# Layer 4's attention: every adapter head in fp32 on TensorE instead of three in four split into fp16 parts

## What was changed

Every adapter head becomes unsplit. Its exponential is written once, in fp32, to one of six buffers, and goes to TensorE as fp32 weights against fp32 values; VectorE's subtraction and the second exponential are no longer there. A head's two halves of queries are issued in two consecutive rounds of the loop, and its values come nine rounds behind rather than ten. For the main branch ScalarE makes the fp16 high part of every second unit rather than of every fourth, GpSimd that of the others. `act_casts`, `low_part` and the exponential below are the callers of the counts. The memory of the split values is now that of the fp32 values of three heads in four.

```diff
@@ -137,14 +137,12 @@
 P4_BUFS = 3
 HL_BUFS = 4
 P4T_BUFS = 6
-PA_BUFS = 2
-AHL_BUFS = 4
+PA_BUFS = 6
 CTX_BANKS = (0, 1, 2, 0, 1, 2, 0, 2)
 CTX_GAPS = {3: (7, 8)}
 VALUE_LAG = 5
 ADAPTER_LAG = 7
-LOW_LAG = 9
-ADAPTER_VALUE_LAG = 10
+ADAPTER_VALUE_LAG = 9
 ADAPTER_HEADS = (0, 2, 1, 3)
 AMAX = 256.0
 
@@ -301,16 +299,22 @@
         p4_hl = [c_hi[:, 0, :], c_hi[:, 1, :], c_lo[:, 0, :], c_lo[:, 1, :]]
         p4_t = [xt_hi[:, 0, :], xt_hi[:, 1, :], xt_lo[:, 0, :], xt_lo[:, 1, :], ag[:, 15 * T:16 * T],
                 sel[:, 4 * T:5 * T]]
-        pa_t = [sel[:, n * T:(n + 1) * T].bitcast(F32) for n in range(PA_BUFS)]
+        pa_t = [sel[:, n * T:(n + 1) * T].bitcast(F32) for n in range(3)] + \
+               [part("cwt"), part("hid_hi"), part("hid_lo")]
         q2_t = [sel[:, 3 * T + n * 2 * P:3 * T + (n + 1) * 2 * P] for n in range(2)]
-        pa_hl = [sel[:, 2 * T:3 * T], cwt[:, :], hid_hi[:, :, :].rearrange("p a c -> p (a c)"),
-                 hid_lo[:, :, :].rearrange("p a c -> p (a c)")]
         ln_ps = sb("ln_ps", [P, 1])
         VC = L4_DIM + 1
         v9 = part("v9").bitcast(F16).rearrange("p (a t c) -> p a t c", a=2, t=NT)
-        av_w = part("av_w").rearrange("p (t c) -> p t c", t=NT)
-        NSPLIT = L4_GROUPS * (HPG - 1)
-        ahl = region[:, 2 * R:2 * R + NT * NSPLIT * VC].bitcast(F16).rearrange("p (a t c) -> p a t c", a=2, t=NT)
+        av_1 = part("av_w").rearrange("p (t c) -> p t c", t=NT)
+        av_3 = region[:, 2 * R:2 * R + NT * L4_GROUPS * (HPG - 1) * VC].rearrange("p (t c) -> p t c", t=NT)
+
+        def adapter_value(t, g, head):
+
+            if head == HPG - 1:
+                return av_1[:, t, g * VC:(g + 1) * VC]
+            c = (g * (HPG - 1) + head) * VC
+            return av_3[:, t, c:c + VC]
+
         mask_sb = ffbuf[:, 0:2 * T].rearrange("p (b q k) -> p b q k", b=B, q=2)
         masked = ffbuf[:, 2 * T:3 * T].rearrange("p (s h k) -> p s h k", s=2, h=2)
         amax_f = small[:, 7, 8:16].rearrange("p (t h) -> p t h", t=2)
@@ -541,14 +543,6 @@
                         (("staged", "pool", "tp", "te") if l == 2 else ()):
                 G[l, name] = sem(f"g{l}_{name}")
 
-        def whole(k):
-
-            return k % HPG == HPG - 1
-
-        def n_split(k):
-
-            return k // HPG * (HPG - 1) + min(k % HPG, HPG - 1)
-
         def fp8_bank(i, k):
 
             return i // 4 * 4 + 2 * k + i % 4 // 2
@@ -559,11 +553,11 @@
 
         def act_casts(n):
 
-            return n % 4 == 3
-
-        def n_whole(k):
-
-            return k // HPG
+            return n % 2 == 1
+
+        def n_act_casts(n):
+
+            return n // 2
 
         def expert_of(l, blk):
 
@@ -965,14 +959,10 @@
                     w = avn.rearrange("p t (g c) -> p (t g) c", c=HPG * L4_DIM)
                     last = (HPG - 1) * L4_DIM
                     part = w[:, :, 0:last].rearrange("p k (h d) -> p k h d", d=L4_DIM)
-                    hl = [ahl[:, a_, :, :].rearrange("p t (g h c) -> p (t g) h c", h=HPG - 1, c=VC)[:, :, :, 0:L4_DIM]
-                          for a_ in range(2)]
-                    nc.gpsimd.tensor_copy(av_w[:, :, :].rearrange("p t (g c) -> p (t g) c", c=VC)[:, :, 0:L4_DIM],
+                    nc.gpsimd.tensor_copy(av_1[:, :, :].rearrange("p t (g c) -> p (t g) c", c=VC)[:, :, 0:L4_DIM],
                                           w[:, :, last:last + L4_DIM])
-                    nc.gpsimd.tensor_copy(hl[0], part).then_inc(a4_piece, 1)
-                    n_pieces[0] += 1
-                    pool.wait_ge(a4_piece, n_pieces[0])
-                    nc.gpsimd.tensor_tensor(hl[1], part, hl[0], ALU.subtract).then_inc(a4_vst, 1)
+                    nc.gpsimd.tensor_copy(av_3[:, :, :].rearrange("p t (g h c) -> p (t g) h c", h=HPG - 1, c=VC)[:, :, :, 0:L4_DIM],
+                                          part).then_inc(a4_vst, 1)
 
                 def low_part(n):
                     hl, p = p4_hl[n % HL_BUFS], p4[n % P4_BUFS].rearrange("p h k -> p (h k)")
@@ -980,10 +970,10 @@
                     if n >= HL_BUFS:
                         pool.wait_ge(land4[n % HL_BUFS], stored1(n % HL_BUFS) + 16 * (n // HL_BUFS))
                     if act_casts(n):
-                        pool.wait_ge(a4_hia, n // 4 + 1)
+                        pool.wait_ge(a4_hia, n_act_casts(n) + 1)
                     else:
                         nc.gpsimd.tensor_copy(hl[:, 0:HALF], p).then_inc(a4_hi, 1)
-                        pool.wait_ge(a4_hi, n + 1 - n // 4)
+                        pool.wait_ge(a4_hi, n + 1 - n_act_casts(n))
                     nc.gpsimd.tensor_tensor(hl[:, HALF:2 * HALF], p, hl[:, 0:HALF], ALU.subtract).then_inc(a4_lo, 1)
 
                 def adapter_maximum(m):
@@ -1599,10 +1589,8 @@
                         pe.wait_ge(a4_ready, 4)
                     if kt == 0 and k % HPG == 0:
                         pe.wait_ge(a4_q2t[m % 2], 16 * (m // 2 + 1))
-                    if kt == 0 and k > 1 and whole(k - 2):
-                        pe.wait_ge(a4_aexp, n_whole(k - 2) + 1)
-                    elif kt == 0 and k > 1:
-                        pe.wait_ge(a4_alo, n_split(k - 2) + 1)
+                    if kt == 0 and k > 1:
+                        pe.wait_ge(a4_aexp, k - 1)
                     j = 2 * b + kt
                     return nc.tensor.matmul(bank[4 + k % 2][:, kt * S:(kt + 1) * S], turned[s][2][r:r + 32, j * P:(j + 1) * P],
                                             q2_t[m % 2][r:r + 32, :], start=True, stop=True, skip_group_check=True)
@@ -1611,30 +1599,15 @@
 
                     m, head = k // HPG, ADAPTER_HEADS[k % HPG]
                     g, b = m // B, m % B
-                    vw = slice(g * VC, (g + 1) * VC)
-                    v = slice((g * (HPG - 1) + head) * VC, (g * (HPG - 1) + head + 1) * VC)
-                    if whole(k):
-                        pe.wait_ge(a4_aexp, n_whole(k) + 1)
-                    else:
-                        pe.wait_ge(a4_alo, n_split(k) + 1)
+                    pe.wait_ge(a4_aexp, k + 1)
                     for qt in parts:
                         i = 2 * b + qt
                         c = ((NT // 2 + i % (NT // 2)) * HPG + head) * VC
                         o = bank[6 + b // 2][:, c:c + VC]
-                        if whole(k):
-                            for kt in range(2):
-                                w = kt * S + qt * P
-                                mm = nc.tensor.matmul(o, pa_t[n_whole(k) % PA_BUFS][:, w:w + P],
-                                                      av_w[:, 2 * b + kt, vw], start=(kt == 0), stop=(kt == 1),
-                                                      skip_group_check=True)
-                        else:
-                            hl = pa_hl[n_split(k) % AHL_BUFS]
-                            pairs = []
-                            for kt in range(2):
-                                w = kt * S + qt * P
-                                pairs.append((hl[:, w:w + P], hl[:, HALF + w:HALF + w + P],
-                                              ahl[:, 0, 2 * b + kt, v], ahl[:, 1, 2 * b + kt, v]))
-                            mm = mm3(o, pairs)
+                        for kt in range(2):
+                            w = kt * S + qt * P
+                            mm = nc.tensor.matmul(o, pa_t[k % PA_BUFS][:, w:w + P], adapter_value(2 * b + kt, g, head),
+                                                  start=(kt == 0), stop=(kt == 1), skip_group_check=True)
                     if parts[-1] == 1:
                         mm.then_inc(a4_apv, 1)
 
@@ -1645,10 +1618,10 @@
                     if 0 <= n - VALUE_LAG < L4_ALL:
                         values(n - VALUE_LAG)
                     k = n - ADAPTER_VALUE_LAG
-                    if k > 0 and whole(k - 1):
+                    if 0 < k <= L4_ALL:
                         adapter_values(k - 1, (1,))
                     if 0 <= k < L4_ALL:
-                        adapter_values(k, (0,) if whole(k) else (0, 1))
+                        adapter_values(k, (0,))
                 output_projection(4, "l4o")
 
             def fp8_gemm():
@@ -1919,19 +1892,10 @@
 
                 def adapter_exponential(k):
                     act.wait_ge(a4_as, k + 1)
-                    if whole(k):
-                        j = n_whole(k)
-                        if j >= PA_BUFS:
-                            act.wait_ge(a4_apv, k + 1 - PA_BUFS * HPG)
-                        nc.scalar.activation(pa_t[j % PA_BUFS], bank[4 + k % 2][:, :], ACT.Exp, scale=1.0 / KS
-                                             ).then_inc(a4_aexp, 1)
-                    else:
-                        j = n_split(k)
-                        if k >= AHL_BUFS + 1:
-                            act.wait_ge(a4_apv, k - AHL_BUFS)
-                        nc.scalar.activation(pa_hl[j % AHL_BUFS][:, 0:HALF], bank[4 + k % 2][:, :], ACT.Exp, scale=1.0 / KS)
```

(24 more changed lines are left out.)

## The computation

```python
def split_heads(x, length):
    return x.reshape(bsz, length, n_heads, head_dim).transpose(0, 2, 1, 3)
q = split_heads(hidden_states @ Wq, q_len)
k = split_heads(hidden_states @ Wk, q_len)
v = split_heads(hidden_states @ Wv, q_len)
...
scores = jnp.einsum('bhqd,bhkd->bhqk', q, k) * inv_sqrt_d
scores = scores + attention_mask
w = jax.nn.softmax(scores.astype(jnp.float32), axis=-1).astype(q.dtype)
attn_output = jnp.einsum('bhqk,bhkd->bhqd', w, v)
a_k = split_heads(adapter @ Wk, adapter_len)
a_v = split_heads(adapter @ Wv, adapter_len)
a_scores = jnp.einsum('bhqd,bhkd->bhqk', q, a_k) * inv_sqrt_d
a_scores = jnp.tanh(gate) * jax.nn.softmax(a_scores.astype(jnp.float32), axis=-1).astype(q.dtype)
attn_output = attn_output + jnp.einsum('bhqk,bhkd->bhqd', a_scores, a_v)
return attn_output.transpose(0, 2, 1, 3).reshape(bsz, q_len, hid) @ Wo
```

## Where the time went without the edit

| | before |
|---|---|
| time, median of 3 runs (lowest to highest) | 1369.23 us (1365.61 to 1371.32) |
| span of the profiled execution | 1367.2 us |
| TensorE matmul busy | 1083.8 us (79%), 11431 instructions |
| TensorE weight loads busy | 709.4 us (52%) |
| VectorE busy | 1081.2 us (79%), 2447 instructions |
| ScalarE busy | 760.6 us (56%), 1506 instructions |
| GpSimd busy | 740.3 us (54%), 831 instructions |

### One profiled run, no edit

The page is one execution under the profiler, slowest core; times in us unless marked ns, Lnnn a source line. Parts: engine busy times, 40 slices in busy tenths (PEclk is TensorE's granted clock), DMA queues, the critical chain, the costliest instruction groups (busy, mean ns, idle before and its releaser), DMA issues.

```text
span 1367.2 us, 30738 instructions
## 1 busy us (share of the span) xinstructions
PE 1083.8 (79%) x11431; PEld 709.4 (52%) x11431; DVE 1081.2 (79%) x2447; ACT 760.6 (56%) x1506; POOL 740.3 (54%) x831
## 2 busy tenths in 40 slices
PE   5830799971699889658998558878888899996998
PEld 3520699951333223537876425555555655653565
DVE  7889577666999999688985798888889576669784
ACT  4437333331698898324443369989999442334432
POOL 5797677755101500023343379889888738671361
PEclk9955899995655555769999855555555599997999
DMA  9952355542499999327962258899899411110000
GB/s 354 404 223 89 101 129 124 130 132 66 73 183 170 175 187 179 87 55 192 227 199 83 56 102 147 156 150 152 147 150 150 89 43 47 59 47 23 24 24 31
DMA packets 401923, 176.33 MB, mean 129 GB/s; under 512 B 364912, under 2 KB 383600, under 8 KB 399344
## 3 DMA queue, kind: packets, MB, share of 16 engines
q1 hardware_dynamic: 395680, 158.80, 51.1%
q0 software_dynamic: 4800, 13.11, 3.3%
q10 hardware_dynamic: 1296, 2.48, 0.6%
HBM read 63.04 MB, written 22.81 MB: 63 GB/s over the span
## 4 chain that ended last, share of the span: by engine, by line
PE 39%; DVE 30%; POOL 9%; ACT 7%; DMA 7%; issue 6%; SPq 2%; ACTq 0%; POOLq 0%; DVEq 0%
PE s_all L1082 24%; DVE small L2572 8%; PE bank L1082 4%; POOL ffbuf L855 2%; PE s_all L1492 2%; POOL c_hi L987 2%; DVE small L2575 2%; DMA xt_hi<-c_lo 2%; PE s_all L1089 2%; PE s_all L1300 1%; POOL c_lo L987 1%; POOL c_hi L985 1%; PE bank L1300 1%; PE bank L1627 1%; ACT arena L1742 1%
## 5 line engine op out<-in xcount | busy, mean ns | idle before, releaser
L1082 PE MATMUL s_all<-xt_hi,arena 128*96 128x128 f16 (+2 forms) x1448 | 201.2, 276 | 11.3 <-DVE xt_lo L2070 5.4
L1889 ACT ACTIVATE arena<-s_all,small 128x1024 int16<-128x1024 f32 x128 | 154.1, 1204 | 19.6 <-DVE small L2575 10.1
L2572 DVE TENSOR_REDUCE small<-s_all 128x1 f32<-128x1024 f32 x128 | 155.5, 1215 | 7.3 <-PE s_all L1492 7.3
L1492 PE MATMUL s_all<-arena 32*128 32x512 f16 x256 | 130.2, 611 | 9.4 <-ACT arena L1889 4.5
L1082 PEld LDWEIGHTS s_all<-xt_hi,arena 128*128 128x128 f16 (+1 forms) x1448 | 104.5, 106 | 61.7 <-DVE xt_lo L2070 6.1
L880 POOL DMA_INDIRECT arena<-rows,slot_misc x24 | 26.2, 1093 | 184.3 <-DVE slot_misc L2216 172.0
L1089 PE MATMUL s_all<-zeros 128*128 128x512 f16 x124 | 40.1, 490 | 105.4 <-DVE moments L2055 57.1
L775 POOL TENSOR_TENSOR arena<-arena,ws_col 128x768 f16<-128x768 f32 (+1 forms) x36 | 50.4, 1399 | 134.7 <-PE bank L1082 120.1
L1082 PEld LDWEIGHTS bank<-arena 128*128 128x128 f16 x2088 | 100.3, 105 | 38.6 <-issue 14.7
L1082 PE MATMUL bank<-arena 128*128 128x9 f16 (+1 forms) x2088 | 114.5, 191 | 7.2 <-DVE arena L2420 3.3
L1557 PE MATMUL s_all<-arena 32*128 32x256 f16 x512 | 91.6, 399 | 35.7 <-DVE small L2652 32.5
(11 more groups left out here) (403 smaller groups left out, 2821.2 us busy)
## 6 DMA issues: line engine op xcount, KB each, us to landing
arena<-in_w_pairs SPq DMA_DIRECT2D x16, 1024.0 KB, 9.9
arena<-in_w_experts SPq DMA_DIRECT2D x48, 320.0 KB, 4.5
arena<-in_w_blocks SPq DMA_DIRECT2D x36, 384.0 KB, 3.0
slots<-zeros SPq DMA_DIRECT2D x1, 8064.0 KB, 31.6
outs<-xn SPq DMA_DIRECT2D x63, 128.0 KB, 2.0
arena<-in_w_attn SPq DMA_DIRECT2D x4, 512.0 KB, 10.1
arena<-arena SPq DMA_TRANSPOSE x122, 2.8
x<-in_x_in SPq DMA_DIRECT2D x2, 512.0 KB, 4.5
```

Source lines behind the costliest of these rows:

```text
L1082: m = nc.tensor.matmul(outp, lhs, rhs, start=(first and n == 0), stop=(last and n == len(steps) - 1), skip_group_check=True)
L1492: m = nc.tensor.matmul(bank[2 * (n % S2_BUFS) + h][:, :], turned[s][0][r:r + 32, i * P:(i + 1) * P], turned[s][1][r:r + 32, h * HALF:(h + ...
L1889: nc.scalar.activation(p2[n % P2_BUFS], s2[n % S2_BUFS], ACT.Exp, bias=small[:, 1, s * L2_UNITS + v:s * L2_UNITS + v + 1], scale=scale_g[s ...
L2572: nc.vector.tensor_reduce(small[:, 0, c:c + 1], s2[(g * L2_UNITS + v) % S2_BUFS], AX.X, ALU.max).then_inc(G[2, "chain"], 1)
```

## Forecast, written ahead of the run

TensorE, nearest to a limit, was to bound the kernel: 137 us of added weight loads less 41 us idle gave +96 us, the timeline +102 us; forecast 1469 us, range 1400 to 1500.

## Timing with the edit

Run time went up by 4.5%.

The changed kernel takes 1429.88 us (median of 4 runs, 1426.09 to 1433.13), the kernel before 1368.24 us beside it: a ratio of 1.0446, 95% interval 1.0419 to 1.0473, or 61.6 us slower. The prediction was 1469 us, range 1400 to 1500.

A forecast was written before the change was run, and what follows sets the result against it.

The forecast's parts named there:

- The main cause: Layer 4's attention: fp32 weight loads at 1.86 us a head against 0.43 split fill TensorE; slower, chance 0.85.
- Nothing else of the change pays or costs: VectorE's 96 fewer subtractions (66.2 us), ScalarE's fewer exponentials and 32 casts moved from GpSimd gain nothing once TensorE is full.
- the idle time that absorbs the new work: TensorE's 38 idle us in 250, about 41 over the stage, absorb part of the new loads: 137 - 41 = +96 us.
- The added work: TensorE's weight loads: 96 heads go from 0.43 to 1.86 us each, +137 us.
- The second sum: Timeline check: 1.98 + 0.93 = 2.91 us a round, 372 us over 128 rounds against about 270, +102 us.
- The way to the other side: TensorE's clock granted at 0.96: fp32 head about 0.93 us, stage some 30 us earlier, 1340 us; faster given 0.12.
- The tail: The work after the last scores gets a little longer; no size given.

## Looking back

### Why the prediction was right about the direction and 39 us too high

**The main cause stands: fp32 weights fill TensorE.** The forecast was that TensorE's own work would set the stage once all adapter heads are fp32. In the changed kernel it is busy 250 of 250 us in the middle of the stage, and it is the whole chain that ended last. A round there (one pass of the loop, with the work of one main unit and one adapter head) takes 2.67 us, the bare sum of TensorE's work: 0.54 us of scores, 0.34 us of the main branch's values, 1.79 us of the fp32 head (eight load and matmul pairs at 0.223 us). A split head costs about 0.39 us. With the exponentials and values in fp16 and all else of the change kept, the kernel took 1348.05 us against 1429.88 us. That 82 us is the price of the fp32 form.

The Trainium skill bears on this in "TensorE: Matmul & The Clock Gate", section "Weight-path perf modes — Fast Weight Load (FWL) and DoubleRow": the fast load is on for weights of 128 columns in a type other than FP32. The page gives its gain as four times in theory, for fp8, and about two as measured. This case's trace agrees in direction: a 128-column fp16 pair takes 0.033 us against 0.223 us for an fp32 one at the same 1.2 GHz, nearly seven times. How much of that is the load's is not shown, as the figures also hold the matmul and whatever else fp32 costs.

**Nothing else of the change pays or costs once TensorE is full.** That was forecast, and holds. With ScalarE's casts put back to every fourth unit the changed kernel took 1429.71 us; with the casts alone moved, the kernel before took 1370.15 us, a ratio of 1.0016 (0.9995 to 1.0037). VectorE's 66 us of subtractions are gone, and it now waits 133 us for scores.

**The step that failed is the idle time that absorbs the new work.** The prediction called TensorE the nearest to a limit before, idle for 38 of 250 us, which made about 41 us over the stage, and so 137 - 41 = +96 us. The stage grew by 63.7 us. By the same busy times, from 810 to 1060 us, TensorE was the least busy of the four engines: 212 us, against 221 for VectorE, 224 for GpSimd and 229 for ScalarE. And its real idle time was larger. These are TensorE's matmuls of the kernel before, with the scores at L1557 (main) and L1607 (adapter), main values and split adapter values at L1082, fp32 adapter values at L1627:

```profile
930.34 1.00 PE L1627 MATMUL bank<-arena 128*128 128x9 f32 x4
931.28 0.39 PE L1557 MATMUL s_all<-arena 32*128 32x256 f16 x2
931.45 0.39 PE L1607 MATMUL s_all<-arena 32*128 32x256 f16 x1
...
933.57 0.39 PE L1557 MATMUL s_all<-arena 32*128 32x256 f16 x2
...
934.12 0.48 PE L1082 MATMUL bank<-arena,xt_lo 128*128 128x9 f16 x12
934.46 0.46 PE L1082 MATMUL bank<-arena 128*128 128x9 f16 x12
934.85 0.40 PE L1557 MATMUL s_all<-arena 32*128 32x256 f16 x2
...
937.11 0.61 PE L1557 MATMUL s_all<-arena 32*128 32x256 f16 x3 [0.91 <-DVE small L2652]
937.71 0.39 PE L1607 MATMUL s_all<-arena 32*128 32x256 f16 x1
```

A round with a split head and no wait takes 1.28 us (933.57 to 934.85). Four kinds of round follow each other, and the shortest of each kind in the stage take 1.28, 1.28, 1.81 (with half an fp32 head) and 2.12 us (with the other half and a split head), 1.62 us on average. The rounds took 2.14 us (271.7 us over the 127 rounds from the first adapter scores to the last), so 0.52 us of each were waits, 66 us in all and not 41. The busy time hid a part: a score matmul is recorded with 0.39 to 0.42 us where the next starts 0.18 us later, and the scores of 937.11 came without the adapter's, which followed at 937.71, where together both take 0.54 us.

The added work was sized nearly right, 137 us by the prediction. A head costs 1.79 - 0.39 = 1.40 us more, so 96 heads add 134 us, less some 4 us at the start of the stage, where three rounds have not yet a full adapter head. Then 130 - 66 = 64 us, which is what the stage grew by. Of the 32 us that the forecast of this stage was too high, 25 are the idle time.

The limit before was elsewhere. The share of each line in the chain of the kernel before, 850 to 1050 us, has GpSimd's parts and the transposing DMAs in front, as it still has with the fp16 form:

```profile
by line: POOL c_hi L987 11.1%; DMA xt_hi<-c_lo 10.7%; issue 9.8%; POOL c_lo L987 8.6%; POOL c_hi L985 7.8%; DMA xt_lo<-c_lo 4.9%; DMA arena<-c_hi 4.8%; ACT arena L1951 4.5%; ACT s_all L1933 4.3%; DMA arena<-c_lo 4.1%; ACT arena L1932 4.1%; 
```

With two heads of four in fp32 the kernel took 1.0005 times the time before (0.9979 to 1.0031), so TensorE took in 32 x 1.40 = 45 us of new work at no cost, more than the 41 us that the prediction gave it in all.

**The second sum failed by the same oversight.** It took one round of 1.98 us that held half an fp32 head, and added another half of 0.93 us: 2.91 us. A round takes 2.67 us. The 1.98 us held a wait of 0.17 us, as the adapter's score starts at 931.45 and the main one at 931.28; without it the round is 1.81 us. The second half head adds 0.85 us, as eight fp32 loads in a row take 1.78 us and four alone 0.93. That is 0.24 us a round, 31 us over 128 rounds. The other 6 us between the forecast 372 us and the 335.4 us measured are the first three rounds, which are 3.7 us shorter as their adapter values are not yet due, and the count, as from the first scores to the last there are 127 rounds and not 128.

**The clock did not rescue it.** The way to the other side was a grant near 0.96, with 1340 us. The granted clock is 0.50 in every stretch of the stage from 810 to 1130 us, with TensorE busy throughout, so the grant did not come. (A head of 1.86 us at 0.50 would have been 0.97 us at 0.96, where the prediction says 0.93.) A time in the 1340s was reached by another way, the fp16 form, still at 0.50.

**The tail grew a little, as forecast.** Of the 64.1 us between the profiled spans 63.7 lie between the first and last adapter scores, and 2.4 behind them; ahead of them the changed kernel is 2.0 us shorter.

### What to carry to other kernels

Before counting on an engine's idle time, or on its lack, measure a round of it from start to start, and look for rounds that wait for nothing: in the kernel before TensorE was busy for 85% of the stage and needed 76% of it. Replacing twelve narrow fp16 matmuls by four fp32 ones cost more TensorE time here, not less, with a moving side of 9 columns; other widths were not run. It was free with two heads in four, where TensorE's round stayed under the one that others set, and cost 61.6 us with all four. If the accuracy needed allows fp16, the adapter without its low part does save time (1348.05 us against 1369.63 here).

### What the runs showed of the hardware

An fp32 matmul with 128x128 weights and 9 moving columns appears as two load and matmul pairs, together 0.45 us at the 1.2 GHz level, against 0.033 us for each fp16 pair in a row. With 64 columns of weights in every second fp32 matmul, eight loads took 1.66 us instead of 1.78: the width of the weights is a small part of the price. The Trainium skill says in "FP8 and Floating Point Precision", section "TensorE Precision Notes", that true FP32 takes four passes through the array; the trace shows two pairs for each matmul, and no run here shows what happens inside one.

Score matmuls with 32 rows cost the same time in company as alone. In the changed kernel four of the main branch and two of the adapter together took 0.54 us from their start to that of the next work. In the last rounds, where no main scores are left, the two of the adapter alone took 0.54 us as well (1115.55 to 1116.09 us), and the rounds still took 2.66 us.

In the changed kernel TensorE was busy for 250 of 250 us at a granted clock of 0.50, the 1.2 GHz level, while from 1160 to 1290 us of the same run it was busy for 127 of 130 us at 1.00, the 2.4 GHz level. Nearly the same busy share stood beside both levels.
